# A new order list for all engines in a fused attention and RWKV kernel

## The chip, the cores and the metric

The kernel runs on one core of a Trainium2 chip. The metric is the device time of one execution in microseconds (us). A core has a matmul engine (TensorE, PE in the profile), VectorE (DVE), ScalarE (ACT), GpSimd (POOL) and SyncE (SP), which here issues all DMA transfers. Each engine runs its own list of instructions in order; engines wait for one another on semaphores.

## The reference

Two layers work on 64 sequences of 64 tokens with 256 features. The first is cross attention with 16 heads of 16 features: queries from `x`, keys and values from `ctx` and `x` together (128 keys, part of them masked), softmax, output projection, RMS norm, and an MLP with GELU. The second is an RWKV block with 32 heads of 8 features. Cut to what matters:

```python
h = concat([ctx, x], axis=1)                      # 128 keys per sequence
q, (k, v) = x @ q_w + q_b, split(h @ kv_w + kv_b)
attn = softmax(where(mask, q k^T / DH, -inf)) v   # 16 heads
a = attn @ out_w + out_b + x
x = gelu(rmsnorm(a) @ mlp_w1 + mlp_b1) @ mlp_w2 + mlp_b2 + x

xa = layernorm(x); sx = shift(xa) - xa            # RWKV, time mixing
m = einsum(tanh((xa + sx * maa_x) @ maa_w1), maa_w2)
w, k, v, r, g = mixes of xa, sx, m through their weights   # w = exp(-exp(.)), g = silu(.)
def step(s, (k, v, w, r)):                        # 64 steps, 32 heads, state 8 x 8
    a = k v^T
    return a + w * s, r (faaaa * a + s)
x = x + (groupnorm(outs) * g) @ Wo.T
xc = layernorm(x)                                 # channel mixing
x = x + sigmoid(xr2 @ fWr.T) * (relu(xk2 @ fWk.T)**2 @ fWv.T)
```

## The kernel before

The 64 sequences go in 8 groups (g = 0 to 7) of 8, so one group has 512 columns (8 sequences of 64 tokens), with features on partitions in two halves of 128. The work of a group is cut into some 190 named steps, each belonging to one engine; the text writes a step with its group, as `scan4:7`. All steps of all groups stand in one list, `RUN` (L132): 1496 entries. The function `walk` of each engine goes through this list and issues the steps that are its own, so the list sets the order on every engine: 392 steps on TensorE, 280 on ScalarE, 584 on VectorE, 144 on GpSimd and 96 on SyncE. Steps wait on semaphores for what they need, wherever they stand:

```python
def walk(steps):
    for g, name in RUN:
        if name in steps:
            steps[name](g)
```

The list also hands out the eight PSUM banks: the loop at L270 gives each use, in the order of the list, the bank whose last reader stands earliest in the list, and TensorE waits for that reader. Groups overlap: the attention of group g + 1 or g + 2 runs beside the RWKV block of group g.

The steps that matter below, with the line that the profile shows for them:

- Attention. `score0` to `score3` (TensorE, L528 and L535) make the scores of a chunk of two sequences, `max` (VectorE, L1055) their maxima, `exp` (ScalarE, L805) the exponentials with their sums, `recip` (VectorE, L1064) the reciprocals, `pnorm` (GpSimd, L1319) the division, `probT` (TensorE, L547) and `probT_out` (ScalarE, L816) the transposes, `pv` (TensorE, L561) the product with the values and `pv_out` (VectorE, L1074 and L1076) its copy to the tile `attn`. `out` (TensorE, L479) is the output projection, `resid` (VectorE, L1088) adds the residual. `v0_out` and `v1_out` (L1046) copy values.
- First layer norm: `ln1_mean`, `ln1_var` (TensorE, L573), `ln1_rstd`, `ln1_out` (ScalarE), `ln1_norm` (VectorE); then `maa1` (TensorE, L616 and L623). `ln2_` are the same for the second one; `ln2_shift` (VectorE, L1276, L1281, L1285) makes `xr2` and `sx2`, the inputs of `fr` and `fk` (TensorE, L479).
- The recurrence runs in 8 parts per group, n = 0 to 7. SyncE spreads v over partitions by DMA (`spread`, tile `vb`, two buffers), GpSimd multiplies with k (`kv`, L1351), VectorE copies the start state in (`seed`, L1215), runs the scan (`scan`, L1227) and multiplies with r (`read`, L1238), TensorE folds two parts at a time into y (`wkv0` to `wkv3`, L706). The tile `st` holds three parts, so a part waits for the fold of an earlier one. `s0_centre` (VectorE, L1199 and L1203) prepares a group's start state.
- Behind it: `add_y0`, `add_y1` (VectorE, L1194), group norm (`gvar`, `gn_rstd`, `gn_norm`, `gn_out`), `gate` (VectorE, L1251), `wo` (TensorE, L479), and at the end of the group `fv` (TensorE, L479) and `x3` (VectorE, L1292 and L1296), which makes the result that `store` writes.

Of the kernel before, what the change touches and what calls it, by code (L numbers as in the profile page):

```python
# [127 lines left out]
for _i in range(HC):  # L128
# [16 lines left out]
    "mk_add:0 dec_tanh:0 rg:0 mv_add:0 k0:2 mr_add:0 mg_scale:0 pv2_out:1 pv3_out:1 pnorm3:1 resid:1 rms:1 rr_out:0 "
    "scan0:0 mw_add:0 kv0:0 rsq_sum:1 r_u_k:0 mg_add:0 bonus_v:0 gate_g:0 read0:0 scan1:0 norm:1 v0:2 mlp1_0:1 "
    "decay_exp:0 wkv0:0 kv1:0 mlp1_1:1 v0_out:2 kv2:0 read1:0 rsq:1 scan2:0 seed3:0 spread1:0 spread2:0 rg_tanh:0 "
    "inv_rms:1 gelu0:1 spread3:0 spread4:0 gelu1:1 spread5:0 q_out:2 spread6:0 load_resid:1 spread7:0 load_keys:2 "
    "spread0:1 next_state:1 seed4:0 spread1:1 mask:2 mlp1_2:1 mlp1_3:1 wkv1:0 kv3:0 spread2:1 kv4:0 spread3:1 read2:0 "
    "mlp2_0:1 scan3:0 read3:0 k1:2 wkv2:0 score0:2 scan4:0 seed5:0 add_y0:0 read4:0 gelu2:1 seed6:0 scan5:0 read5:0 "  # L150
    "mlp2_1:1 scan6:0 kv5:0 kv6:0 k0_out:2 gelu3:1 k1_out:2 seed7:0 x1_0:1 max0:2 scan7:0 read6:0 kv7:0 spread4:1 "
    "x1_1:1 store:0 x1_sum:1 seed0:1 read7:0 v1:2 v1_out:2 ln1_mean:1 exp0:2 ln1_cent:1 ln1_sq:1 spread5:1 recip0:2 "
    "spread6:1 add_y1:0 wkv3:0 gn_sq:0 score1:2 pnorm0:2 probT0:2 ln1_var:1 gvar:0 exp1:2 max1:2 ysq_sum:0 sq1_sum:1 "
    "recip1:2 probT0_out:2 ln1_rstd:1 gn_rstd:0 probT1_out:2 score2:2 gn_out:0 pv0:2 pnorm1:2 probT1:2 max2:2 "
    "gn_norm:0 ln1_norm:1 pv1:2 gate:0 pv0_out:2 ln1_shift:1 wo:0 maa1:1 ln1_out:1 exp2:2 ln2_mean:0 pnorm2:2 x2:0 "
    "x2_sum:0 recip2:2 mix0:1 pv1_out:2 ln2_cent:0 mw0_scale:1 maa1_tanh:1 mv0_scale:1 mw1_scale:1 ln2_sq:0 mix1:1 "
# [1272 lines left out]
```

## Time and profile before

| what | value |
|---|---|
| time, median of 3 runs | 1111.02 us (1107.42 to 1113.35) |
| profiled execution | 1112.29 us, its span 1110.5 us |
| TensorE busy | 960.7 us, 87% of the span, 5032 matmuls |
| VectorE busy | 799.1 us, 72% |
| ScalarE busy | 610.1 us, 55% |
| GpSimd busy | 422.6 us, 38% |
| mean granted TensorE clock | 0.942 of full speed |

The page cuts the span in 40 equal slices of 27.8 us and gives the busy share of each engine in tenths:

```profile
PE   6799799979998899979998899969899798978244
DVE  1532549977886787965878779866996689969942
ACT  3854865497337864296634784287533884155022
PEclk9899899999999999999998899989999999989567
```

TensorE is at 9 or more tenths in many slices of the middle, dips to 6 to 8 between them once or twice per group, and falls to 2 in the end, where the clock that it is granted (PEclk) falls to 5 to 7 tenths. VectorE is full in the slices just before.

### The profile page before, as it was taken

The numbers are of one execution on the slowest core, as the hardware profiler recorded it, in microseconds if no ns is written. First come the engines' busy times: TensorE is split into PE (matmuls) and PEld (weight loads), VectorE is DVE, ScalarE is ACT, GpSimd is POOL, SyncE is SP. The second block draws the span as 40 slices with busy tenths as digits, with TensorE's granted clock in tenths as the row PEclk, the third lists the DMA queues.
The fourth block names the chain that finished last, engine by engine and source line by source line (L and its number), as shares of the span: only waits on it lengthen the run. The fifth ranks groups of instructions, "written<-read, shape, count | busy, mean of one in ns | idle before, by whom it ended". The sixth has DMA issues, their size and how long they took to land. (4 is left out here: it accounts for less than half of the span.)

```text
span 1110.5 us, 14545 instructions
## 1 busy us (share of the span) xinstructions
PE 960.7 (87%) x5032; PEld 476.4 (43%) x5032; DVE 799.1 (72%) x1062; ACT 610.1 (55%) x1677; POOL 422.6 (38%) x292
## 2 busy tenths in 40 slices
PE   6799799979998899979998899969899798978244
PEld 3645454435444543445445453434444453333011
DVE  1532549977886787965878779866996689969942
ACT  3854865497337864296634784287533884155022
POOL 0410472247242582237422463326530384235400
PEclk9899899999999999999998899989999999989567
DMA  7200144304341065123451054500750046206500
GB/s 299 70 1 1 49 57 66 62 37 53 57 65 48 1 95 78 21 68 44 60 90 48 1 67 51 104 1 2 113 79 0 2 68 88 39 8 87 76 0 19
DMA packets 28185, 60.37 MB, mean 54 GB/s; under 512 B 2928, under 2 KB 4048, under 8 KB 27728
## 3 DMA queue, kind: packets, MB, share of 16 engines
q1 hardware_dynamic: 28112, 59.45, 30.7%
q8 instruction: 40, 0.66, 0.2%
q14 instruction: 33, 0.27, 0.1%
HBM read 21.69 MB, written 4.19 MB: 23 GB/s over the span
## 5 line engine op out<-in xcount | busy, mean ns | idle before, releaser
L1351 POOL TENSOR_TENSOR st<-vb,k_sb 128x1008 f32<-128x1008 f32 x64 | 162.9, 2555 | 277.0 <-PE bank L706 188.5
L1319 POOL TENSOR_TENSOR work<-work,precip 128x512 f32<-128x512 f32 x128 | 132.8, 1063 | 290.9 <-DVE precip L1064 290.7
L805 ACT ACTIVATE work<-bank,nmax 128x128 f32<-128x128 f32 x512 | 179.1, 406 | 73.6 <-DVE nmax L1055 41.5
L1227 DVE TENSOR_TENSOR_SCAN st<-wsh,st 128x512 f32<-128x512 f32 x128 | 191.1, 1537 | 6.1 <-POOL st L1351 5.1
L805 ACT ACTIVATION_READ_ACCUMULATOR work<-bank,nmax 128x1 f32 x512 | 126.7, 247 | 0.0
L1329 POOL TENSOR_TENSOR ring<-ring,xa 128x512 f32<-128x512 f32 x80 | 100.8, 1291 | 55.0 <-DVE ring L1163 49.2
L479 PE MATMUL bank<-kT,wt 128*128 128x512 f32 x256 | 113.9, 596 | 2.0 <-DVE kT L1121 1.8
L479 PE MATMUL bank<-ring,wt 128*128 128x512 f32 x256 | 115.0, 597 | 0.1
L595 PE MATMUL bank<-work,wt 128*128 128x512 f32 x256 | 112.7, 595 | 0.0
L1055 DVE TENSOR_REDUCE nmax<-bank 128x4 f32<-128x512 f32 x128 | 79.3, 682 | 32.6 <-PE bank L535 32.5
L1238 DVE TENSOR_TENSOR st<-st,r_sb 128x1024 f32<-128x1024 f32 x64 | 98.7, 1554 | 0.5
L547 PE MATMUL bank<-con,work 128*128 128x128 f32 x512 | 77.2, 299 | 18.8 <-POOL work L1319 13.2
L840 ACT ACTIVATE work<-bank,cols 128x512 f32<-128x512 f32 x64 | 43.5, 689 | 89.0 <-PE bank L479 89.0
L479 PE MATMUL bank<-h,wt 128*128 128x512 f32 x192 | 88.9, 608 | 0.8 <-ACT qx L781 0.5
L816 ACT ACTIVATE work<-bank 128x512 f32<-128x512 f32 x128 | 68.5, 613 | 26.2 <-PE bank L547 26.1
L547 PEld LDWEIGHTS bank<-con,work 128*128 128x128 f32 x512 | 61.6, 152 | 43.7 <-POOL work L1319 31.5
L771 ACT ACT_TABLE_LOAD x60 | 77.0, 1283 | 1.1
L479 PEld LDWEIGHTS bank<-kT,wt 128*128 128x128 f32 x256 | 47.9, 190 | 64.7 <-issue 59.3
L595 PEld LDWEIGHTS bank<-work,wt 128*128 128x128 f32 x256 | 48.1, 190 | 62.5 <-issue 62.5
L479 PEld LDWEIGHTS bank<-ring,wt 128*128 128x128 f32 x256 | 47.3, 190 | 57.5 <-issue 54.5
L479 PE MATMUL bank<-xr,wt 128*128 128x512 f32 x128 | 60.5, 617 | 11.6 <-DVE xr L1281 7.5
L1064 DVE RECIPROCAL precip<-psums 128x4 f32<-128x4 f32 x128 | 19.4, 169 | 66.5 <-ACT work L805 66.2
(128 smaller groups left out, 1432.3 us busy)
## 6 DMA issues: line engine op xcount, KB each, us to landing
vb<-v_sb SPq DMA_DIRECT2D x128, 256.0 KB, 6.2
h<-in_tokens SPq DMA_DIRECT2D x8, 1024.0 KB, 5.6
x<-in_xres SPq DMA_DIRECT2D x8, 512.0 KB, 8.0
result<-xr SPq DMA_DIRECT2D x8, 512.0 KB, 7.3
wt<-in_weights SPq DMA_DIRECT2D x1, 2656.0 KB, 20.4
mask_i<-in_mask SPq DMA_DIRECT2D x8, 256.0 KB, 6.1
wt<-in_weights SPq DMA_DIRECT2D x1, 2048.0 KB, 14.8
wt<-in_weights SPq DMA_DIRECT2D x1, 1024.0 KB, 7.7
```

The costliest lines, as they stand in the source:

```text
L479: mm = nc.tensor.matmul(out_tile, weight[:, kc, c * P:(c + 1) * P], moving(kc), start=(kc == 0), stop=(kc == chunks - 1))
L547: mm = nc.tensor.transpose(tile(f"probT{ch}{r}", g)[:, i * P:(i + 1) * P], prob[:, r, i, :], const("ident"))
L595: mm = nc.tensor.matmul(tile(f"mlp{c}", g)[:, :], w("mlp2", HC)[:, kc, c * P:(c + 1) * P], hid[:, kc, :], start=(kc == 0), stop=(kc == HC ...
L771: nc.scalar.preload_act_table_set(name)
L805: e = nc.scalar.activation(prob[:, r, i, :], tile(f"score{ch}{r}", g)[:, i * KEYS:(i + 1) * KEYS], ACT.Exp, bias=nmax[:, ch % 2, r, i:i + ...
L816: nc.scalar.activation(probT[:, r, :, :].rearrange("p i q -> p (i q)"), tile(f"probT{ch}{r}", g)[:, :], ACT.Copy).then_inc(s["probT_ready" ...
L1055: nc.vector.tensor_reduce(nmax[:, ch % 2, r, :], tile(f"score{ch}{r}", g)[:, :].rearrange("p (i k) -> p i k", k=KEYS), AX.X, ALU.max, nega ...
L1227: scan = nc.vector.tensor_tensor_scan(part(g, n)[:, j, :], wsh[:, c, :, :].rearrange("p b t -> p (b t)"), part(g, n)[:, j, :], 0.0, ALU.mu ...
L1238: nc.vector.tensor_tensor(part(g, n), part(g, n), both(r_sb[:, c, :]), ALU.mult).then_inc(s["rs_ready"], 1)
L1319: nc.gpsimd.tensor_tensor(prob[:, r, :, :], prob[:, r, :, :], precip[:, ch % 2, r, :].unsqueeze(2).broadcast_to([P, CB * DC, KEYS]), ALU.m ...
L1329: nc.gpsimd.tensor_tensor(y, y, xa[:, c, :, 1:T + 1], ALU.add).then_inc(s[f"mixed_{m}"], 1)
L1351: nc.gpsimd.tensor_tensor(part(g, n).rearrange("p j (b t) -> p j b t", b=GB)[:, :, :, 1:T], spread[:, :, :, 0:T - 1], k_of, ALU.mult).then ...
```

## The change

The list `RUN` is replaced by another one with the same 1496 entries, in another order; nothing else differs, and all line numbers stay. The rules of the list hold as before: the steps' waits are the same, and the banks follow from the list. Of the steps that an engine has, the longest common subsequence of old and new order holds 313 of 392 on TensorE, 242 of 280 on ScalarE, 412 of 584 on VectorE, 130 of 144 on GpSimd and 74 of 96 on SyncE; the rest has moved, mostly by a few places. The first two lines of the list, as an example of the diff:

```diff
 RUN = [(int(g), n) for n, g in (x.split(":") for x in (
-    "k0:0 q:0 mask:0 max0:0 s0_centre:0 k1:0 k0_out:0 q_out:0 k1_out:0 score0:0 v0:0 exp0:0 v1:0 probT0:0 score1:0 "
-    "score2:0 seed0:0 seed1:0 pnorm0:0 pv0:0 recip0:0 v0_out:0 v1_out:0 probT0_out:0 probT1:0 pv1:0 score3:0 max1:0 "
...
+    "mask:0 k0:0 q:0 k1:0 q_out:0 max0:0 k0_out:0 score0:0 v0:0 k1_out:0 exp0:0 v1:0 score1:0 probT0:0 s0_centre:0 "
+    "score2:0 pv0:0 v0_out:0 pnorm0:0 recip0:0 v1_out:0 probT0_out:0 probT1:0 exp1:0 pnorm1:0 score3:0 pv1:0 pnorm2:0 "
...
```

Three places are shown as they stand on the engine's own list. The first is VectorE in the last group, from the scan of part 0 on. L1227 is a scan, L1238 a read, L1215 a seed, L1181 `gate_g:7`, L1188 `bonus_v:7`, L1292 and L1296 are `x3:6`. Before:

```order
L1227 SCALAR_TENSOR_TENSOR st<-wsh,st 128x512 x2
L1181 SCALAR_TENSOR_TENSOR g_sb<-g_sb,bank 128x512 x2
L1227 SCALAR_TENSOR_TENSOR st<-wsh,st 128x512 x4
L1238 TENSOR_TENSOR st<-st,r_sb 128x1024 x3
L1292 SCALAR_TENSOR_TENSOR sq_t<-sq_t,bank 128x512 x2
L1296 SCALAR_TENSOR_TENSOR xr<-sq_t,x 128x512 x2
L1188 TENSOR_TENSOR y<-v_sb,bank 128x1024
L1215 COPY st<-state 128x16
L1227 SCALAR_TENSOR_TENSOR st<-wsh,st 128x512 x2
```

After, from the same scan of part 0 on:

```order
L1227 SCALAR_TENSOR_TENSOR st<-wsh,st 128x512 x2
L1238 TENSOR_TENSOR st<-st,r_sb 128x1024
L1227 SCALAR_TENSOR_TENSOR st<-wsh,st 128x512 x2
L1238 TENSOR_TENSOR st<-st,r_sb 128x1024
L1227 SCALAR_TENSOR_TENSOR st<-wsh,st 128x512 x2
L1188 TENSOR_TENSOR y<-v_sb,bank 128x1024
L1215 COPY st<-state 128x16 x2
L1238 TENSOR_TENSOR st<-st,r_sb 128x1024
L1227 SCALAR_TENSOR_TENSOR st<-wsh,st 128x512 x2
```

And after, at the end of the same run, from the scan of part 6 on (L1194 are `add_y0:7` and `add_y1:7`, which stood together behind the last read before):

```order
L1227 SCALAR_TENSOR_TENSOR st<-wsh,st 128x512 x2
L1194 TENSOR_TENSOR y<-bank,y 128x512
L1215 COPY st<-state 128x16
L1238 TENSOR_TENSOR st<-st,r_sb 128x1024
L1227 SCALAR_TENSOR_TENSOR st<-wsh,st 128x512 x2
L1238 TENSOR_TENSOR st<-st,r_sb 128x1024
L1292 SCALAR_TENSOR_TENSOR sq_t<-sq_t,bank 128x512 x2
L1296 SCALAR_TENSOR_TENSOR xr<-sq_t,x 128x512 x2
L1194 TENSOR_TENSOR y<-bank,y 128x512
```

Each read moved up behind its scan, `x3:6` moved from behind the third read to behind the last, and `add_y0:7` moved ahead of the last two reads.

The second is VectorE where the second layer norm of group 0 meets the attention of group 2: L1276, L1281 and L1285 are `ln2_shift:0`, each pair of L1074 and L1076 is one `pv_out` of group 2 (chunk 2, then chunk 3), L1199 and L1203 are `s0_centre:2`, L1227 is `scan0:1` and L1238 `read0:1`. Before:

```order
L1276 TENSOR_TENSOR sx<-xa 128x512 x2
L1281 SCALAR_TENSOR_TENSOR xr<-sx,cols,xa 128x512 x2
L1285 SCALAR_TENSOR_TENSOR sx<-sx,cols,xa 128x512 x2
L1074 TENSOR_SCALAR attn<-bank,con 128x256
L1076 SCALAR_TENSOR_TENSOR attn<-bank,con,attn 128x256
L1227 SCALAR_TENSOR_TENSOR st<-wsh,st 128x512 x2
L1199 TENSOR_REDUCE s_mean<-state 128x16
L1203 SCALAR_TENSOR_TENSOR state<-s_mean,state 128x64 x2
L1074 TENSOR_SCALAR attn<-bank,con 128x256
L1076 SCALAR_TENSOR_TENSOR attn<-bank,con,attn 128x256
L1238 TENSOR_TENSOR st<-st,r_sb 128x1024
```

After:

```order
L1074 TENSOR_SCALAR attn<-bank,con 128x256
L1076 SCALAR_TENSOR_TENSOR attn<-bank,con,attn 128x256
L1276 TENSOR_TENSOR sx<-xa 128x512 x2
L1281 SCALAR_TENSOR_TENSOR xr<-sx,cols,xa 128x512 x2
L1285 SCALAR_TENSOR_TENSOR sx<-sx,cols,xa 128x512 x2
L1074 TENSOR_SCALAR attn<-bank,con 128x256
L1076 SCALAR_TENSOR_TENSOR attn<-bank,con,attn 128x256
L1199 TENSOR_REDUCE s_mean<-state 128x16
L1203 SCALAR_TENSOR_TENSOR state<-s_mean,state 128x64 x2
L1227 SCALAR_TENSOR_TENSOR st<-wsh,st 128x512 x2
L1238 TENSOR_TENSOR st<-st,r_sb 128x1024
```

`pv2_out:2` moved ahead of the shift, and `pv3_out:2`, whose result `out:2` on TensorE waits for, moved from behind the scan and the state's centring to right behind the shift.

The third is VectorE at the end of group 3: L1126 and L1098 are `x1_1:4` and `x1_sum:4`, L1215 is `seed7:3`, L1055 `max0:5`, L1227 and L1238 `scan7:3` and `read7:3`, L1064 `recip0:5`. Before:

```order
L1126 SCALAR_TENSOR_TENSOR x<-bank,cols,x 128x512
L1098 TENSOR_TENSOR t<-x 128x512
L1215 COPY st<-state 128x16
L1055 TENSOR_REDUCE nmax<-bank 128x4 x4
L1227 SCALAR_TENSOR_TENSOR st<-wsh,st 128x512 x2
L1238 TENSOR_TENSOR st<-st,r_sb 128x1024
L1064 RECIPROCAL precip<-psums 128x4 x4
```

After:

```order
L1126 SCALAR_TENSOR_TENSOR x<-bank,cols,x 128x512 x2
L1098 TENSOR_TENSOR t<-x 128x512
L1055 TENSOR_REDUCE nmax<-bank 128x4 x4
L1215 COPY st<-state 128x16
L1227 SCALAR_TENSOR_TENSOR st<-wsh,st 128x512 x2
L1238 TENSOR_TENSOR st<-st,r_sb 128x1024
L1064 RECIPROCAL precip<-psums 128x4 x4
```

`max0:5` and `seed7:3` changed places.

## Rows read from the trace of the kernel before

**Rows 1.** Stretches: busy us (and instructions) per engine, TensorE clock, DMA share, GB/s.
```profile
0.00:66.00 66.00, 46.16 (x409) 31.08 (x410) 21.09 (x61) 39.31 (x154) 16.56 (x20) 0.95 0.43 155
66.00:1007.60 941.60, 865.98 (x4519) 428.74 (x4517) 711.28 (x941) 547.60 (x1488) 384.81 (x263) 0.97 0.31 49
1007.60:1110.50 102.90, 48.55 (x108) 16.53 (x106) 66.75 (x62) 23.20 (x36) 21.21 (x9) 0.71 0.27 41
```
**Rows 2.** Timeline, TensorE, last group: start, us, line, operation, [idle before <-releaser].
```profile
1037.75 1.93 PE L706 MATMUL bank<-st,con 128*32 128x512 f32 x8 [7.49 <-DVE st L1238]
...
1058.11 1.93 PE L706 MATMUL bank<-st,con 128*32 128x512 f32 x8 [7.12 <-DVE st L1238]
```
**Rows 3.** Timeline, TensorE, the output projection of group 2.
```profile
285.30 5.40 PE L479 MATMUL bank<-attn,wt 128*128 128x512 f32 x8 [2.44 <-DVE attn L1076]
```
**Rows 4.** Timeline, TensorE, `wo` of groups 2 and 6.
```profile
492.91 3.70 PE L479 MATMUL bank<-y,wt 128*128 128x512 f32 x8 [1.17 <-DVE y L1251]
...
979.53 6.53 PE L479 MATMUL bank<-y,wt 128*128 128x512 f32 x8 [4.51 <-DVE y L1251]
```
**Rows 5.** Timeline, VectorE, last group: `x3:6`, `read4:7`, `read7:7`, `add_y0:7`.
```profile
1026.55 1.27 DVE L1292 SCALAR_TENSOR_TENSOR sq_t<-sq_t,bank 128x512 f32<-128x512 f32 x2
1027.74 5.04 DVE L1296 SCALAR_TENSOR_TENSOR xr<-sq_t,x 128x512 f32<-128x512 f32 x2
...
1039.98 3.29 DVE L1238 TENSOR_TENSOR st<-st,r_sb 128x1024 f32<-128x1024 f32 x1
...
1056.83 1.23 DVE L1238 TENSOR_TENSOR st<-st,r_sb 128x1024 f32<-128x1024 f32 x1
1057.97 0.68 DVE L1194 TENSOR_TENSOR y<-bank,y 128x512 f32<-128x512 f32 x1
```
**Rows 6.** One line of all groups, L1296: ns min/median/max.
```profile
L1296 DVE SCALAR_TENSOR_TENSOR xr<-sq_t,x x16: 678/684/2802, 302.0 to 1106.3; 128x512 f32<-128x512 f32 x16
```
**Rows 7.** Timeline, GpSimd, last group: kv products of parts 3 and 4.
```profile
1027.18 5.05 POOL L1351 TENSOR_TENSOR st<-vb,k_sb 128x1008 f32<-128x1008 f32 x2 [8.38 <-issue]
```
**Rows 8.** Timeline, VectorE, ahead of `out:2`.
```profile
276.89 3.97 DVE L1227 TENSOR_TENSOR_SCAN st<-wsh,st 128x512 f32<-128x512 f32 x2
...
281.18 3.15 DVE L1203 SCALAR_TENSOR_TENSOR state<-s_mean,state 128x64 f32<-128x64 f32 x2
...
284.76 0.48 DVE L1076 SCALAR_TENSOR_TENSOR attn<-bank,con,attn 128x256 f32<-128x256 f32 x1
```
**Rows 9.** Timeline, TensorE, last fold of group 3.
```profile
598.73 1.17 PE L706 MATMUL bank<-st,con 128*32 128x512 f32 x8 [2.96 <-DVE st L1238]
```
**Rows 10.** Timeline, VectorE, ahead of that fold.
```profile
590.48 2.31 DVE L1215 COPY st<-state 128x16 f32<-128x16 f32 x1
592.69 2.47 DVE L1055 TENSOR_REDUCE nmax<-bank 128x4 f32<-128x512 f32 x4
```
**Rows 11.** Timeline, TensorE, first fold of group 5.
```profile
801.33 1.06 PE L706 MATMUL bank<-st,con 128*32 128x512 f32 x8 [2.06 <-DVE st L1238]
```
**Rows 12.** Timeline, VectorE, `max1:0` in the start.
```profile
36.90 2.48 DVE L1055 TENSOR_REDUCE nmax<-bank 128x4 f32<-128x512 f32 x4 [1.42 <-PE bank L535]
```
**Rows 13.** Timeline, TensorE, `pv2:1` and `wo:0`.
```profile
141.93 1.08 PE L561 MATMUL bank<-work,v_tok 128*32 128x128 f32 x32
...
238.89 3.70 PE L479 MATMUL bank<-y,wt 128*128 128x512 f32 x8 [0.96 <-DVE y L1251]
```
**Rows 14.** Timeline, ScalarE, ahead of `exp0:7`.
```profile
855.00 1.28 ACT L771 ACT_TABLE_LOAD   x1
856.29 0.69 ACT L853 ACTIVATE t<-bank,eps_ln 128x512 f32<-128x512 f32 x1
```
**Rows 15.** Timeline, VectorE, end of `pv3_out:5`.
```profile
662.30 0.48 DVE L1076 SCALAR_TENSOR_TENSOR attn<-bank,con,attn 128x256 f32<-128x256 f32 x1
```
**Rows 16.** DMA issues of v: KB each, median us from issue to landing.
```profile
vb<-v_sb SPq DMA_DIRECT2D x128, 256.0 KB, 6.2
```
**Rows 17.** Waits: us in total, times, longest.
```profile
POOL st L1351 <- DMA vb<-v_sb: 65.1, 17, 12.0
```

232 rows, old and new, of the table RUN are left out of this document.

## The prediction

> **What bounds the kernel now.** I read three views: a table of stretches, then the timelines of TensorE and VectorE at the places where TensorE stands still, then the orders of both lists beside them. The table of stretches [rows 1] cuts the span in three. In the middle, from 66 to 1007.6 us, TensorE is busy 865.98 of 941.60 us: that stretch is bound by TensorE, and idle there is 75.6 us. In the start it idles 66.00 - 46.16 = 19.8 us, and in the end 102.90 - 48.55 = 54.4 us, where VectorE is the busiest engine with 66.75 us and TensorE is granted 0.71 of its full clock. So a new order can pay in two ways: it fills or shortens TensorE's idle time, or it shortens VectorE's run of work in the last group. An idle stretch costs twice, since TensorE comes back at its lower clock: the wkv fold of the last group takes 1.93 us each time after 7 us of idle [rows 2], and the eight 512-column matmuls of `out:2` take 5.40 us after 2.44 us of idle [rows 3], where the same eight of `wo:2` take 3.70 us [rows 4].
>
> The profiled execution took 1112.29 us, 1.27 above the median of the runs (1111.02). I make the sum against the former and take 1.27 off for the forecast. The change adds no instruction and takes none away, so every term is a wait or a place in a queue. A step is named with its group, as `scan4:7`.
>
> **The last group's run on VectorE.** Before, VectorE has no idle time from the LN2 shift to `read7:7` (its rows there carry no wait), which ends at 1058.06, and TensorE's last fold starts 0.05 us later [rows 2, 5]. Of that run the change takes out `x3:6` (two gating and two adding instructions of the group before) and puts it behind `read7:7`; it brings in `add_y0:7`, 0.68 us, which stood behind `read7:7`. `x3:6` held 1.27 + 5.04 us [rows 5], of which its own part is 1.27 + 2 x 0.684 = 2.64 us by the median of its adding instruction over all groups [rows 6]. The rest, some 3.7 us, is time in which two kv products of GpSimd ran (5.05 us for two) [rows 7]. The neighbours show the same: `read4:7` takes 3.29 us where `read7:7` takes 1.23 [rows 5]. The kv products are not removed, and the scans and reads that now stand there have two inputs in SBUF as well. I therefore take the 2.64 us and let the rest fall on the next instruction. That `x3` now stands behind `read7:7` costs little, since VectorE waits there for the fold of 1.93 us [rows 2]: 2.64 + 0.05 - 1.98 leaves about 0.7 us over. Sum: -2.64 + 0.68 + 0.7 = **-1.3 us**. The ends: -6.31 + 0.68 + 0.7 = -4.9 if nothing else pays for the kv products, and +0.7 if the run is held by the kv products instead and only the tail behind it counts.
>
> The Trainium skill, page "SBUF — State Buffer", section "Who interferes with whom", speaks of this: GpSimd and VectorE share one pair of ports, held for a whole instruction, and a VectorE instruction with two SBUF inputs is shut out by a GpSimd instruction that reads SBUF. By that rule the 3.7 us pass to another instruction of the run and the term is -1.3; by a reading in which the long 5.04 us belong to `x3` itself it would be -4.9. The trace agrees with the rule as far as the two reads show it (3.29 and 1.23 us).
>
> **Group 1 under group 2.** TensorE waits 2.44 us for `pv3_out:2` and then runs `out:2` in 5.40 us [rows 3]. On VectorE `pv3_out:2` ends at 285.24; ahead of it stand `scan0:1` (3.97 us) and `s0_centre:2` (3.15 us for its second half) [rows 8]. After, it stands right behind the LN2 shift, ahead of both, so that its inputs are done while TensorE is still in `fk:0` and `fr:0`: the wait of 2.44 us goes, and 5.40 - 3.70 = 1.70 us of low clock with it, **-4.1 us**. Late next are `scan0:1` and `read0:1`, by 1 us, with the fold they feed behind `out:2` and `fv:0` on TensorE, which cover it. The other end is 0, if another step in that place waits as long.
>
> **Other idle places.** End of group 3: the fold `wkv3:3` waits 2.96 us for `read7:3` [rows 9]; ahead of that stands `seed7:3`, a copy of 2.31 us because it starts beside a kv product, and then `max0:5` of 2.47 us [rows 10]. After, `max0:5` goes first, and the seed comes when the kv product is over; I take half of the seed's time, **-1.2** (0 to -2.96). Group 5: `fv:4` stands ahead of `wkv0:5`, which waited 2.06 us [rows 11], but `pv3_out:6` now stands behind `scan0:5`, the pattern that cost 2.44 us above: **-1.5** (-2.06 to +2.4). Start: `score1:0` goes ahead of `probT0:0`, and VectorE's `max1:0` waited 1.42 us for it [rows 12]: **-1.2** (0 to -1.42). Group 2: `gn_out:2` goes ahead of `probT1_out:4` on ScalarE, and `wo:2`, which waited 1.17 us, ahead of `pv1:4` [rows 4]: **-1.0** (0 to -1.17). Group 6: `add_y0:6` comes earlier, `gate:6` ahead of `ln1_norm:7`, and `wo:6` waited 4.51 us [rows 4]; most of that wait is a chain through ScalarE that keeps its steps, so **-1.0** (0 to -4.51).
>
> **What gets worse.** `rk:0` goes ahead of `pv2:1` on TensorE: it waits for `mk_add:0`, and `pv2:1` (1.08 us [rows 13]) no longer fills that wait: **+1.1** (0 to 1.1). `pv0_out:2`, two VectorE instructions of some 0.48 us each [rows 8], goes ahead of `gate:0`, for which `wo:0` waited 0.96 us [rows 13]: **+0.9** (0 to 1.0). On ScalarE `ln1_rstd:6` with its table load (1.28 + 0.69 us for the load and the first half [rows 14]) moves behind `exp0:7`, ahead of `probT0_out:7`, `gn_out:5` and `ln1_out:6`, which release `wo:5` and `maa1:6`: **+1.0** (0 to 2.6, twice the load). `out:5` goes ahead of `fr:3` and `fk:3`, while `pv3_out:5` still stands behind the LN2 shift of group 3 and ended at 662.78 [rows 15]; TensorE would be free for `out:5` at 661.4 or so: **+1.4** (0 to 3.1, which is 1.4 and the 1.70 us of low clock above).
>
> Sum: -1.3 - 4.1 - 1.2 - 1.5 - 1.2 - 1.0 - 1.0 = -11.3; +1.1 + 0.9 + 1.0 + 1.4 = +4.4; together -6.9 us. 1112.29 - 6.9 = 1105.4, and against the median 1111.02 - 6.9 = **1104.1 us**. With all terms at their good end (-4.9 - 4.1 - 2.96 - 2.06 - 1.42 - 1.17 - 4.51, losses 0) it is -21.1, 1090; with all at their bad end (+0.7 + 2.4 + 1.1 + 1.0 + 2.6 + 3.1) it is +10.9, 1122. Edits that I cost at nothing (masks, seeds, gelu and q copies, mixing weights, loads of residuals and keys) move within stretches where their engine has idle time and TensorE goes on with dense steps that are ready; where that cover is gone they cost up to their own length, which the bad end has room for.
>
> **The rivals.** *Nothing moves*: each starved phase keeps the same TensorE steps and is bound by the ScalarE chain from the exponentials to the two layer norms, so that what one place gives the next takes. For it: 4.4 of 11.3 us are already offset, and of the 54.4 us of idle in the end I find 1.3. Against it: the 4.1 us of `out:2` stand in a stretch where TensorE was short of nothing else. Time 1109 to 1114.
>
> *The middle shrinks broadly*: with all engines' lists made anew, every group's idle of 75.6 / 7 = 10.8 us loses some 2 us beside the terms above, and low clock with it, in all -14 more: about 1090. For it: idle of 1 to 3 us is in all groups, and some of it comes with low clock. Against it: apart from small swaps, the set of TensorE's steps between two layer-norm waits is the same.
>
> *Slower through the v spreads*: on SP's queue `spread5` moves ahead of `spread4` in group 2, `spread4` ahead of `spread3` in groups 1, 3, 4 and 5, and `spread6` ahead of `spread5` in group 3. A spread that goes first waits for a later kv product, since there are two buffers, and the one behind it is held in the queue with it; its landing of 6.2 us [rows 16] then falls after that wait. GpSimd waits 65.1 us on these transfers already [rows 17]. It decides from the point where VectorE reaches `scan4` before `kv4` is there. With three such places on the path, 3 x 6.2 = 18.6 us: 1104.1 + 18.6 = 1123. Against it: the next kv product mostly waits for a fold, not for its spread.
>
> *The change doesn't do what it says*: neither the wait ahead of `out:2` nor the run of the last group shortens. Then -4.1 and -1.3 fall out: 1109.5.
>
> **How the numbers follow.** A measurement of this kernel tells about 0.5% from no change, 5.6 us: below 1105.5 is faster, above 1116.6 slower. Forecast 0.43, spread over 1098 to 1110, two thirds of it below 1105.5 (0.29 faster, 0.14 same); nothing moves 0.17 (same); the middle shrinks 0.19 (faster); the spreads 0.17 (slower); the change doesn't do what it says 0.04 (same). Faster 0.48, same 0.35, slower 0.17. The likeliest is 1104; the likeliest case alone has 1098 to 1110. The range of 1089 to 1120 holds the forecast, both same cases, two thirds of the shrinking middle and some of the slower one.
>
> **What would show it.** `out:2` without a wait and at 3.7 us; the last group's reads and scans ending some 2 us earlier relative to the LN2 shift, and `x3:6` of 2.6 to 2.8 us behind `read7:7`; `wkv3:3` waiting less than 2 us; `wo:0` and `rk:0` a microsecond later beside their predecessors; `out:5` with a wait of 1 to 3 us. The prediction is wrong if TensorE's idle in the middle falls by more than 15 us or rises, or if the scans of groups 1 to 5 wait for kv products.

## The result and the profile after

The kernel with the new list took 1108.19 us, the median of 20 runs (1104.01 to 1113.46), beside 1111.83 us for 20 runs of the kernel before (1104.59 to 1115.62). The ratio is 0.9968, with a 95% interval of 0.9954 to 0.9983: 3.6 us faster, between 1.9 and 5.1. The forecast was 1104 us, 6.9 us below the median of before. The direction was right and the size half of what was said; the time lies in the band that the prediction called no change.

The page of the new kernel, its span, busy times and three lines of slices:

```profile
span 1105.1 us, 14533 instructions
...
PE 958.4 (87%) x5032; PEld 472.2 (43%) x5032; DVE 787.1 (71%) x1062; ACT 611.2 (55%) x1679; POOL 426.6 (39%) x292
...
PE   5889799989999799979998899978999799978444
...
DVE  0542548977977777876888769667887779969942
...
PEclk9899899989999999999999999999999999988767
```

TensorE is busy 2.3 us less. VectorE is busy 12 us less, as much as its scans alone lost (L1227, 191.1 us before and 179.1 now in the page's groups); its other changes cancel. The last slices show a clock of 7, 6 and 7 tenths, before 5, 6 and 7.

The same three stretches as in [rows 1] (stretch, its length, busy us and instructions of TensorE, its weight loads, VectorE, ScalarE and GpSimd, then TensorE's granted clock, DMA share, GB/s):

```profile
0.00:66.00 66.00, 46.85 (x408) 30.79 (x408) 21.10 (x61) 38.58 (x154) 16.70 (x20) 0.95 0.42 155
66.00:1007.60 941.60, 861.58 (x4518) 423.97 (x4518) 702.82 (x943) 552.05 (x1496) 389.63 (x264) 0.97 0.31 49
1007.60:1105.10 97.50, 49.99 (x106) 17.45 (x106) 63.19 (x61) 20.52 (x31) 20.26 (x9) 0.73 0.26 41
```

Against [rows 1] the last stretch lost 5.4 us; TensorE's idle time there fell from 54.4 to 97.50 - 49.99 = 47.5 us. Those are single executions, though, and the runs below show how far one execution stands from the next. So the places are read one by one.

**The place of the largest term.** On TensorE `out:2`, which waited 2.44 us and ran 5.40 us before [rows 3], in the new kernel, and the step `mlp1_0:2` (with the one behind it) some 16 us later:

```profile
288.04 3.60 PE L479 MATMUL bank<-attn,wt 128*128 128x512 f32 x8
...
304.40 7.13 PE L479 MATMUL bank<-kT,wt 128*128 128x512 f32 x16 [2.11 <-DVE kT L1121]
```

The wait ahead of `out:2` is gone and the eight matmuls take 3.60 us, as forecast. But `mlp1_0:2`, which had no wait before, now stands still for 2.11 us, for `norm:2` on VectorE (tile `kT`, L1121). VectorE in the same place:

```profile
277.51 3.50 DVE L1285 SCALAR_TENSOR_TENSOR sx<-sx,cols,xa 128x512 f32<-128x512 f32 x2
...
297.64 3.43 DVE L1296 SCALAR_TENSOR_TENSOR xr<-sq_t,x 128x512 f32<-128x512 f32 x2
301.00 1.21 DVE L1188 TENSOR_TENSOR y<-v_sb,bank 128x1024 f32<-128x1024 f32 x1
302.13 2.22 DVE L1121 TENSOR_TENSOR kT<-qx,v_tok 128x1024 f32<-128x1024 f32 x1
```

`x3:0` (the second line is its second half) and `bonus_v:1` (L1188) stand ahead of `norm:2`; in the list before, `norm:2` stood ahead of both. And the last part of the LN2 shift (L1285) takes 3.50 us instead of 1.42, while a kv product of GpSimd runs beside it (277.99 to 280.46); `fk:0` reads it and, moved ahead of `fr:0`, waits for it (shown with the second execution below).

**The last group.** VectorE from the end of the LN2 shift to `add_y1:7`:

```profile
1008.75 3.35 DVE L1285 SCALAR_TENSOR_TENSOR sx<-sx,cols,xa 128x512 f32<-128x512 f32 x2
1012.02 4.46 DVE L1227 TENSOR_TENSOR_SCAN st<-wsh,st 128x512 f32<-128x512 f32 x2
...
1025.65 3.34 DVE L1238 TENSOR_TENSOR st<-st,r_sb 128x1024 f32<-128x1024 f32 x1
...
1035.84 1.18 DVE L1215 COPY st<-state 128x16 f32<-128x16 f32 x1
...
1038.06 4.46 DVE L1227 TENSOR_TENSOR_SCAN st<-wsh,st 128x512 f32<-128x512 f32 x2
...
1046.52 1.65 DVE L1215 COPY st<-state 128x16 f32<-128x16 f32 x1
...
1051.58 1.23 DVE L1238 TENSOR_TENSOR st<-st,r_sb 128x1024 f32<-128x1024 f32 x1
1052.72 1.28 DVE L1292 SCALAR_TENSOR_TENSOR sq_t<-sq_t,bank 128x512 f32<-128x512 f32 x2
1053.92 1.28 DVE L1296 SCALAR_TENSOR_TENSOR xr<-sq_t,x 128x512 f32<-128x512 f32 x2
1055.12 0.68 DVE L1194 TENSOR_TENSOR y<-bank,y 128x512 f32<-128x512 f32 x1
```

The run from `scan0:7` to the end of `read7:7` takes 1052.81 - 1012.02 = 40.8 us, before 1058.06 - 1012.03 = 46.0. `x3:6`, 6.31 us in [rows 5], takes 2.5 us behind it. Two us of that are given back ahead of it: the last part of the LN2 shift takes 3.35 us, before 1.41.

### The profile page after: what moved, and what is told of

The parts are those of the page before. It is cut to its first block and busy times, and to the rows that moved or that the text cites. A ratio compares the mean times of both kernels' runs of the same rounds, so it can differ in the third digit from the quotient of the medians.

```text
span 1105.1 us, 14533 instructions
## 1 busy us (share of the span) xinstructions
PE 958.4 (87%) x5032; PEld 472.2 (43%) x5032; DVE 787.1 (71%) x1062; ACT 611.2 (55%) x1679; POOL 426.6 (39%) x292
## 5 line engine op out<-in xcount | busy, mean ns | idle before, releaser
L1351 POOL TENSOR_TENSOR st<-vb,k_sb 128x1008 f32<-128x1008 f32 x64 | 168.6, 2645 | 275.7 <-PE bank L706 181.7
L1319 POOL TENSOR_TENSOR work<-work,precip 128x512 f32<-128x512 f32 x128 | 130.5, 1042 | 280.5 <-DVE precip L1064 280.3
L805 ACT ACTIVATE work<-bank,nmax 128x128 f32<-128x128 f32 x512 | 179.1, 407 | 66.8 <-DVE nmax L1055 33.3
L1227 DVE TENSOR_TENSOR_SCAN st<-wsh,st 128x512 f32<-128x512 f32 x128 | 179.1, 1441 | 14.3 <-POOL st L1351 11.9
L1055 DVE TENSOR_REDUCE nmax<-bank 128x4 f32<-128x512 f32 x128 | 79.3, 681 | 27.1 <-PE bank L535 27.0
L1238 DVE TENSOR_TENSOR st<-st,r_sb 128x1024 f32<-128x1024 f32 x64 | 94.3, 1480 | 0.8
L840 ACT ACTIVATE work<-bank,cols 128x512 f32<-128x512 f32 x64 | 42.9, 690 | 85.6 <-PE bank L479 85.5
L547 PE MATMUL bank<-con,work 128*128 128x128 f32 x512 | 71.8, 286 | 11.2 <-POOL work L1319 5.4
L479 PE MATMUL bank<-xr,wt 128*128 128x512 f32 x128 | 64.2, 648 | 12.8 <-DVE xr L1281 11.1
L547 PEld LDWEIGHTS bank<-con,work 128*128 128x128 f32 x512 | 58.0, 146 | 33.1 <-POOL work L1319 20.8
L1064 DVE RECIPROCAL precip<-psums 128x4 f32<-128x4 f32 x128 | 19.0, 168 | 68.6 <-ACT work L805 68.6
```

Source lines behind the costliest of these rows:

```text
L479: mm = nc.tensor.matmul(out_tile, weight[:, kc, c * P:(c + 1) * P], moving(kc), start=(kc == 0), stop=(kc == chunks - 1))
L547: mm = nc.tensor.transpose(tile(f"probT{ch}{r}", g)[:, i * P:(i + 1) * P], prob[:, r, i, :], const("ident"))
L805: e = nc.scalar.activation(prob[:, r, i, :], tile(f"score{ch}{r}", g)[:, i * KEYS:(i + 1) * KEYS], ACT.Exp, bias=nmax[:, ch % 2, r, i:i + ...
L1055: nc.vector.tensor_reduce(nmax[:, ch % 2, r, :], tile(f"score{ch}{r}", g)[:, :].rearrange("p (i k) -> p i k", k=KEYS), AX.X, ALU.max, nega ...
L1227: scan = nc.vector.tensor_tensor_scan(part(g, n)[:, j, :], wsh[:, c, :, :].rearrange("p b t -> p (b t)"), part(g, n)[:, j, :], 0.0, ALU.mu ...
L1238: nc.vector.tensor_tensor(part(g, n), part(g, n), both(r_sb[:, c, :]), ALU.mult).then_inc(s["rs_ready"], 1)
```

## The experiments

All kernels below have the same steps as before, in another order; all ratios are to the kernel before. To find where the gain lies, the first four join the two lists where they have the same entries on both sides: at position 579 (`mlp2_1:3`, about 460 us), 1231 (about 880 us) and 1353 (`ln1_cent:7`, about 970 us).

**e1_tail.** The new order from `ln1_cent:7` on.

```diff
+RUN = before[:1353] + new[1353:]
```

> The list of before up to the mean-subtraction of the first layer norm of group 7 (ln1_cent:7), the new list's order from there on. Theory 1 (the two traces' drift is real, place by place): from mlp2_1:7 to the last fv:7 the new trace gains 3.6 us, so 3 to 4 us faster than before (ratio 0.9965 to 0.9973), with the LN2 shift of group 6 about 9.4 us long and the run from scan0:7 to read7:7 about 41 us instead of 46. Theory 2 (the prediction's terms): wo:6 -1.0 and the last group -1.3, so 2.3 us faster, run of 44 us. Theory 3 (drift between two single profiles is scatter): the run keeps 46 us and the ratio is 1.000.

Measured: 0.9981 (0.9958 to 1.0004). The time alone can't tell theory 1 from 2, but the profile does: the LN2 shift took 9.24 us, and the run from `scan0:7` to `read7:7` 1052.66 - 1011.80 = 40.9 us. Both come back as in the new kernel, so the change in the last group is real, its gain some 3 us from the LN2 shift on.

**e2_early.** The new order up to `mlp2_1:3`.

```diff
+RUN = new[:579] + before[579:]
```

> The new list's order up to mlp2_1:3 (about 466 us), the order of before from there on. Theory 1: the new trace is 2.9 us late by then, so 2 to 3 us slower than before (1.002 to 1.003), with out:2 at 3.6 us and no wait, but a wait of about 2 us ahead of mlp1_0:2. Theory 2: -1.2 -4.1 +1.1 +0.9, so 3.3 us faster (0.997). Theory 3: 1.000.

Measured: 1.0044 (1.0019 to 1.0070), slower. `out:2` runs 3.60 us without a wait, and `mlp1_0:2` waits 2.11 us, as theory 1 said. The prediction's terms for this part, -3.3 us, fall. About 2 us are the joint itself: `wkv2:2` stands there and waits 2.24 us, with at most 0.25 in either list.

**e3_middle** and **e4_late.** The new order between the joints, and from the first joint to the end.

```diff
+RUN = before[:579] + new[579:1231] + before[1231:]
```

> The new list's order from mlp2_1:3 to the second layer norm's mean of group 5 (ln2_mean:5, about 880 us), the order of before ahead of it and behind it. Theory 1: the new trace gains some 5 to 6 us there, so 4 to 6 us faster (0.995 to 0.9965); most of it at the end of group 3, where wo:3 runs at full clock (3.7 us, before 5.37). Theory 2: -1.0 -1.2 -1.5 +1.4 +1.0, so 1.3 us faster (0.999). Theory 3: 1.000.

```diff
+RUN = before[:579] + new[579:]
```

> The order of before up to mlp2_1:3, the new list's order from there on: what the new list would be without its early part. Theory 1: -5.5 -3 = 8 to 9 us faster than before (0.992 to 0.993), so faster than the new list as a whole (0.9968). Theory 2: -1.3 -2.3 = 3.6 us faster (0.9968), slower than the new list would be by the prediction. Theory 3: 1.000.

Measured: 0.9973 (0.9953 to 0.9994) and 0.9981 (0.9964 to 0.9999). The interval of e3_middle holds theory 1 in part and theory 2 as well, so it doesn't tell them apart. e4_late falls short of theory 1 and agrees with theory 2 (0.9968): it is not faster than the new list. The drift between two single traces that theory 1 used is thus no safe measure, and the profiles say why. The order up to `mlp2_1:3` is the same in before, e1_tail, e3_middle and e4_late. `out:2` on TensorE in e1_tail:

```profile
284.71 5.40 PE L479 MATMUL bank<-attn,wt 128*128 128x512 f32 x8 [2.40 <-DVE attn L1076]
```

And in e4_late:

```profile
286.28 3.70 PE L479 MATMUL bank<-attn,wt 128*128 128x512 f32 x8 [2.40 <-DVE attn L1076]
```

The wait is 2.40 us in both, and behind it the same matmuls take 5.40 us in the one and 3.70 us in the other. The granted clock over `out:2` (the number behind GpSimd's count) in before, where it took 5.40 us too:

```profile
285.30:289.80 4.50, 4.50 (x7) 1.94 (x8) 2.04 (x2) 1.62 (x3) 0.20 (x1) 0.62 0.79 93
```

And in e4_late:

```profile
286.28:289.90 3.62, 3.62 (x9) 1.71 (x10) 2.02 (x2) 1.65 (x3) 0.18 (x1) 1.00 0.91 102
```

0.62 is a mix of the two levels, mostly half of full clock, which sets in just behind the start of `out:2`, and then full; 1.00 is full clock all through. This wait comes back in all six executions of the old order (2.40 to 2.58 us); the lower clock behind it comes in three of them.

**s1_out2.** One step of the list of before moved: the prediction's largest term alone.

```diff
-pv2_out:2 scan0:1 s0_centre:2 pv3_out:2 read0:1
+pv2_out:2 pv3_out:2 scan0:1 s0_centre:2 read0:1
```

> The list of before with one VectorE step moved: pv3_out:2 right behind pv2_out:2, ahead of scan0:1 and s0_centre:2 (the PSUM banks stay those of before). Theory 1 (the prediction's term alone): the wait of 2.44 us ahead of out:2 goes and out:2 runs 3.6 to 3.7 us; norm:2 is not delayed, so mlp1_0:2 waits for nothing; 4.1 us against a profile of before in which out:2 took 5.40, 2.4 us against one in which it took 3.70, as it did in two of four executions of this order; ratio 0.997 to 0.998. Theory 2 (the wait moves on): TensorE waits instead for the fold or for norm:2 further on, and the place is worth nothing; 1.000.

Measured: 0.9960 (0.9940 to 0.9980), 4.4 us faster, as much as the whole new list gains or more (3.6; the two intervals overlap). TensorE at `out:2` and `mlp1_0:2`:

```profile
284.86 3.60 PE L479 MATMUL bank<-attn,wt 128*128 128x512 f32 x8
...
297.76 3.60 PE L479 MATMUL bank<-kT,wt 128*128 128x512 f32 x8
```

No wait ahead of either. Theory 1 stands: the term of -4.1 us is about what this move is worth when the steps around it keep their places.

**s2_max0.** One step moved: the end of group 3.

```diff
-seed7:3 max0:5 scan7:3 read7:3
+max0:5 seed7:3 scan7:3 read7:3
```

> The list of before with one VectorE step moved: max0:5 ahead of seed7:3 (banks as before). Theory 1: the wait ahead of wkv3:3 falls from 2.96 to 1.8 us, and from there to maa1:4 another 0 to 3 us go, by whether the clock of wo:3, pv1:5 and probT1:5 falls in that execution; 1 to 3 us, ratio 0.997 to 0.999. Theory 2 (the gain of the new list at the end of group 3 was a lucky clock): the wait falls by 1.2 us and nothing else changes; 0.999. Theory 3: nothing; 1.000.

Measured: 0.9969 (0.9949 to 0.9989), 3.4 us faster (1.2 to 5.7). The fold on TensorE, which waited 2.96 us in [rows 9]:

```profile
598.88 1.06 PE L706 MATMUL bank<-st,con 128*32 128x512 f32 x8 [1.90 <-DVE st L1238]
```

The wait fell by 1.06 us. Theory 1's rest, a shorter idle time that keeps the clock up, agrees with the time but is not shown by it: the interval reaches down to 1.2.

**s3_x3.** One step moved: `x3:6` alone, behind the last read.

```diff
-read2:7 x3:6 bonus_v:7 ... read7:7 add_y0:7
+read2:7 bonus_v:7 ... read7:7 x3:6 add_y0:7
```

> The list of before with one VectorE step moved: x3:6 from behind read2:7 to behind read7:7 (banks handed out anew, which touches only the end). Theory 1 (the prediction's working: the kv products shut out the next instruction instead): the run from scan0:7 to read7:7, 46.0 us before, takes 43.4, x3:6 takes 2.5 us at its end, and the end comes 1.9 us earlier; ratio 0.998. Theory 2 (the long 5.04 us belong to x3): the run takes 39.8 us and the end comes 5.6 us earlier; 0.995. Theory 3: reads and seeds of the old order wait longer for kv products and the run keeps 46 us; 1.000 or above.

Measured: 0.9994 (0.9973 to 1.0014). The time can't tell 2 us from nothing, but VectorE's rows tell the theories apart:

```profile
1026.58 1.22 DVE L1188 TENSOR_TENSOR y<-v_sb,bank 128x1024 f32<-128x1024 f32 x1 [2.13 <-PE bank L693]
1027.72 1.61 DVE L1215 COPY st<-state 128x16 f32<-128x16 f32 x1
...
1052.15 1.23 DVE L1238 TENSOR_TENSOR st<-st,r_sb 128x1024 f32<-128x1024 f32 x1
1053.30 1.28 DVE L1292 SCALAR_TENSOR_TENSOR sq_t<-sq_t,bank 128x512 f32<-128x512 f32 x2
1054.49 1.29 DVE L1296 SCALAR_TENSOR_TENSOR xr<-sq_t,x 128x512 f32<-128x512 f32 x2
```

`x3:6` takes 2.5 us behind `read7:7`; the run takes 1053.38 - 1009.89 = 43.5 us, as theory 1 said (43.4), and not 39.8. The 3.8 us by which `x3:6` had been too long did not go: 2.13 us are now a wait of `bonus_v:7` for TensorE, and the seed behind it takes 1.61 us instead of 0.17.

**s4_mended.** The new list with five steps put back.

```diff
-score2:2 gvar:0            +gvar:0 score2:2
-rk:0 pv2:1                 +pv2:1 rk:0
-x3:0 bonus_v:1 norm:2      +norm:2 x3:0 bonus_v:1
-x3:4 seed3:5 read2:5 v0_out:7  +v0_out:7 x3:4 seed3:5 read2:5
-r_u_k:7 kv2:7              +kv2:7 r_u_k:7
```

> The new list with five steps put back or moved (banks as in the new list): gvar:0 ahead of score2:2, pv2:1 ahead of rk:0, norm:2 ahead of x3:0, v0_out:7 right behind norm:6, kv2:7 ahead of r_u_k:7. Theory 1 (the new list lost its gain at these places): gn_rstd:0 no longer waits for gvar:0, 1.4 us at wo:0; the wait of 2.11 us ahead of mlp1_0:2 goes; the 0.6 us in mlp1_0:6 go; the LN2 shift of group 6 takes 7.3 instead of 9.45 us, which gives 0 to 2 us at the end; pv2:1 covers a wait only if score3:1 no longer takes 1.0 us for its bank, so 0 to 1. In all 4 to 6 us faster than the new list, ratio to before 0.992 to 0.993. Theory 2 (the early loss is spread over many places): 1 to 2 us faster than the new list, 0.995 to 0.996.

Measured: 0.9993 (0.9972 to 1.0014), no faster than the new list: both theories fall. Some of the repairs did what they should, and the time came back elsewhere; `gvar:0` and `pv2:1`, put back, now wait 1.76 and 0.60 us themselves. VectorE at `norm:2` and the first half of `x3:0`:

```profile
299.25 1.23 DVE L1121 TENSOR_TENSOR kT<-qx,v_tok 128x1024 f32<-128x1024 f32 x1 [3.78 <-ACT v_tok L831]
300.40 1.28 DVE L1292 SCALAR_TENSOR_TENSOR sq_t<-sq_t,bank 128x512 f32<-128x512 f32 x2
```

TensorE there, in the second half of `v0:3`:

```profile
301.73 3.57 PE L512 MATMUL bank<-wt,h 128*128 128x256 f32 x8 [2.23 <-DVE sq_t L1292]
```

`norm:2` is done 3.9 us earlier than in the new kernel's trace (2.8 us, counted from `rk:1` in each), but TensorE now waits 2.23 us in `v0:3`, the step ahead of `mlp1_0:2`: its second PSUM bank is the one that `x3:0` (L1292) reads, and `x3:0` came later. With the banks that the new list hands out it could not have both; in before and s1_out2 the same step gets another bank. In the last group, with `kv2:7` first:

```profile
1013.41 1.42 DVE L1285 SCALAR_TENSOR_TENSOR sx<-sx,cols,xa 128x512 f32<-128x512 f32 x2
1014.75 4.42 DVE L1227 TENSOR_TENSOR_SCAN st<-wsh,st 128x512 f32<-128x512 f32 x2
1019.20 2.11 DVE L1238 TENSOR_TENSOR st<-st,r_sb 128x1024 f32<-128x1024 f32 x1
1021.23 3.42 DVE L1227 TENSOR_TENSOR_SCAN st<-wsh,st 128x512 f32<-128x512 f32 x2
```

The LN2 shift is short again (1.42 us in its last part), and `read0:7` and `scan1:7` pay 0.9 and 1.1 us instead: the time that one instruction no longer lost beside GpSimd's product, the next two lost.

**b1_three** and **b2_late_out2.** The two single moves with the new end, and the first single move with the new list from `mlp2_1:3` on.

```diff
+RUN = before[:1353] + new[1353:]      # and pv3_out:2 behind pv2_out:2, max0:5 ahead of seed7:3
```

> Before with three things together: pv3_out:2 behind pv2_out:2, max0:5 ahead of seed7:3, and the new list's order from ln1_cent:7 on. Theory 1 (the three gains lie on the path one behind the other and add up): 0.9960, 0.9969 and 0.9981 give 0.991, 1102 to 1103 us, faster than both kernels. Theory 2 (a gain at one place is given back at a later one): 0.996 to 0.997, as each alone.

```diff
+RUN = before[:579] + new[579:]        # and pv3_out:2 behind pv2_out:2
```

> The order of before up to mlp2_1:3 with pv3_out:2 behind pv2_out:2, the new list's order from there on (e4_late and s1_out2 together). Theory 1: 0.9981 x 0.9960 = 0.994, 2 to 3 us faster than the new list: the early part of the new list is what it lost. Theory 2: 0.997 or above, no faster than the new list.

Measured: 0.9935 (0.9911 to 0.9959) with a median of 1103.80 us, and 0.9949 (0.9928 to 0.9971) with 1105.13 us. The product of the three single ratios is 0.991, and each of them is uncertain by 0.002. b1_three agrees with it within that and not with theory 2, so the three gains add up at least in the main. b2_late_out2 agrees with theory 1, though its interval just reaches the 0.997 of theory 2. b1_three is clearly faster than before. Its interval ends just below the new list's ratio of 0.9968, whose own interval begins at 0.9954: it is probably faster than the new list too.

**a2_again.** The new list once more.

> The new list again, for a second profile of the same program. Theory 1 (waits come back, low clock is a matter of the execution): waits ahead of fk:0 (0.97), mlp1_0:2 (2.11), out:5 (1.57), and in q:6 (1.38) come back within 0.2 us, while steps such as wo:3 (3.70) or mlp1_0:7 (5.40) change between about 3.7 and 5 to 6 us. Theory 2: every duration comes back within 0.2 us.

Measured: 1104.95 us. TensorE at `fk:0`, `out:2` and `mlp1_0:2` in this execution:

```profile
276.06 3.70 PE L479 MATMUL bank<-sx,wt 128*128 128x512 f32 x8 [0.97 <-DVE sx L1285]
...
283.04 3.60 PE L479 MATMUL bank<-attn,wt 128*128 128x512 f32 x8
...
299.40 7.13 PE L479 MATMUL bank<-kT,wt 128*128 128x512 f32 x16 [2.11 <-DVE kT L1121]
```

These waits come back to the hundredth. The time of `wo:3` does not. In the new kernel's first profile:

```profile
619.76 3.70 PE L479 MATMUL bank<-y,wt 128*128 128x512 f32 x8 [2.02 <-DVE y L1251]
```

And in this one:

```profile
614.95 5.40 PE L479 MATMUL bank<-y,wt 128*128 128x512 f32 x8 [2.06 <-DVE y L1251]
```

Theory 1 stands for the waits that it names. Not every wait comes back so: `wo:2` in the old order waits 1.17 us in three executions (3.70 us long) and 2.3 to 2.5 us in three others (5.40 to 6.72 us long).

## Why the prediction was right in direction and wrong in size

With twelve profiles (all but s4_mended's), each stretch of the program was executed several times in the old order and in the new one. The table gives its mean length on TensorE, from the start of one step to the start of another, and in brackets the shortest and longest and how many executions. Executions in which a single move or a joint of the two lists changes the stretch are left out.

| stretch, start to start | term | forecast | old order | new order | difference |
|---|---|---|---|---|---|
| start to `mlp2_1:0` | start | -1.2 | 97.6 (96.5 to 98.2, 9) | 97.5 (96.6 to 98.0, 3) | -0.1 |
| to `rv:0` | `rk:0` | +1.1 | 50.3 (49.2 to 51.6, 9) | 49.9 (49.8 to 50.1, 3) | -0.4 |
| `mlp2_1:1` to `maa1:1` | `wo:0` | +0.9 | 34.2 (33.2 to 35.8, 9) | 35.3 (33.4 to 37.1, 3) | +1.1 |
| `rk:1` to `mlp1_1:2` | `out:2` | -4.1 | 43.4 (42.5 to 44.2, 6) | 43.4 (43.4 to 43.4, 3) | 0.0 |
| `mlp2_1:3` to `maa1:3` | group 2, `wo:2` | -1.0 | 38.7 (36.9 to 41.2, 6) | 36.3 (36.3 to 36.4, 5) | -2.3 |
| `maa1:3` to `mlp2_1:4` | none | 0 | 85.5 (85.3 to 85.6, 7) | 86.9 (86.4 to 87.3, 5) | +1.5 |
| `mlp2_1:4` to `maa1:4` | end of group 3 | -1.2 | 41.4 (40.0 to 43.2, 5) | 39.6 (38.2 to 40.3, 5) | -1.8 |
| `maa1:4` to `mlp2_1:5` | `out:5` | +1.4 | 93.1 (92.8 to 93.7, 7) | 94.7 (94.5 to 95.3, 5) | +1.6 |
| `mlp2_1:5` to `mlp2_1:6` | group 5 | -1.5 | 119.1 (118.3 to 120.1, 7) | 118.5 (115.9 to 121.6, 5) | -0.6 |
| `mlp2_1:6` to `maa1:6` | group 6, ScalarE | +1.0 | 35.8 (34.9 to 36.5, 7) | 37.5 (35.6 to 38.7, 5) | +1.7 |
| `maa1:6` to `mlp2_1:7` | none | 0 | 85.4 (84.6 to 86.5, 7) | 86.5 (85.6 to 87.5, 4) | +1.1 |
| `mlp2_1:7` to `maa1:7` | `wo:6` | -1.0 | 24.9 (24.2 to 25.1, 5) | 24.5 (24.2 to 24.7, 6) | -0.4 |
| `maa1:7` to the end of `fv:7` | last group | -1.3 | 118.9 (118.2 to 119.2, 5) | 116.3 (115.4 to 117.9, 6) | -2.6 |

Each stretch holds the same steps of TensorE in both orders. The one of group 5 is not cut at `maa1:5`, since `pv1:6` stands ahead of it in the new order and behind it in the old one.

**The step that failed most** is the term of `out:2`, -4.1 us, which came out as 0.0. Its first half held: the wait of 2.44 us went and `out:2` runs at full clock. The sentence that failed is the one on what is late next. It named the scan, the read and the fold, and said that `out:2` and `fv:0` cover them. It missed `norm:2`, put behind `x3:0` and `bonus_v:1` in the same place of the list, for which TensorE waits 2.11 us, and `fk:0`, moved ahead of `fr:0`, which waits 0.97 us for the long LN2 shift. The two waits come back in all three executions that have the new order here, and together they make up 3.1 of the 3.6 us that the stretch falls short of s1_out2. So the other end that the prediction gave for this term (0, if another step waits as long) is what came. That the price was right and the cover was not is shown by s1_out2: the move alone took the stretch to 39.8 us, 3.6 below the old mean, in all three kernels that have it, and the time 4.4 us down. Putting `norm:2` ahead again doesn't give it back in the new list: in s4_mended the stretch is 45.1 us, with the wait in `v0:3`. The price itself counted the 1.70 us of low clock in full; three of six executions of the old order have it (44.2 us) and three don't (42.5 to 42.7).

**The edits costed at nothing** are the second miss. Two stretches without a term became longer, by 1.5 and 1.1 us; in the second `out:7` waits 1.22 us, before 0.18. Waits without a term stand in two others as well: in the stretch of group 5 `wkv3:4` waits where it did not before, and inside the stretch of `out:5` the step `q:6` stands still in its middle for a PSUM bank that `v0_out:6` reads, behind `norm:5` on VectorE (the first two rows, `out:5` first; the third is `wkv3:4`):

```profile
661.53 3.70 PE L479 MATMUL bank<-attn,wt 128*128 128x512 f32 x8 [1.57 <-DVE attn L1076]
...
685.83 1.98 PE L479 MATMUL bank<-h,wt 128*128 128x512 f32 x4 [1.38 <-DVE v_tok L1046]
...
727.74 1.07 PE L706 MATMUL bank<-st,con 128*32 128x512 f32 x8 [1.98 <-DVE st L1238]
```

The prediction looked at what the moved steps wait for and not at the banks, which the list hands out too.

**Mis-sized but right in direction.** The last group gave 2.6 us instead of 1.3. The move of `x3:6` itself was sized well: s3_x3 shortened the way from the LN2 shift to the end of `add_y1:7` from 56.0 to 54.3 us, 1.7. But the way to that number was not quite the one told: of the 3.8 us that were to fall on the next instruction, 2.1 became a wait for TensorE, so that the sum fits is in part luck. The rest of the gain goes with a difference that the rows show and no run tests alone: in the new order short seed copies meet GpSimd's products and get 1.0 to 1.5 us longer, where scans and reads of the old order lost 2.1 each. The Trainium skill, page "SBUF — State Buffer", section "Who interferes with whom", which the prediction weighed, says that a VectorE instruction with two inputs in SBUF contends with a GpSimd instruction that reads SBUF. The trace agrees, with 3.34 us for a read beside the products and 1.23 for one without. Group 2 (-2.3 for -1.0) and the end of group 3 (-1.8 for -1.2) gained more than forecast, group 5 (-0.6 for -1.5) and `wo:6` (-0.4 for -1.0) less. At the end of group 3 the wait itself fell as forecast, from 2.96 to 1.77 us. In group 5 the wait of 2.06 us ahead of `wkv0:5` went, and the 1.98 us of `wkv3:4` came. In group 2 the old order varies between 36.9 and 41.2 us and the new one not at all (36.3 to 36.4), with the wait ahead of `wo:2` gone in its trace (1.17 us, now 0.10). That the clock stays up because of this is not shown: in s4_mended `wo:2` waits 0.10 us and takes 5.40.

**Near the forecast.** `out:5` waits 1.57 us (1.4 forecast); this term held. Where other terms came near, the path was not the one named, and the nearness is luck. The stretch of the ScalarE move in group 6 became 1.7 us longer (1.0), but `wo:5` waits 1.73 us now and 1.93 before, and `maa1:6` for nothing in either order; new are 1.06 us in `v1:7`, for a bank that `exp0:7` reads, and 0.78 us ahead of `score0:7`. `wo:0` waits 0.96 us in either order, so that its cost (0.9) did not come; the 1.1 us of its stretch lie inside the scatter, and putting `gvar:0` back (s4_mended) left the stretch at 37.1 us. `rk:0`, which was to wait a microsecond more, waits for nothing now; a new wait of 0.96 us stands ahead of `score3:1`, for a bank, and the stretch kept its length within the scatter. The term of the start came out as nothing: VectorE's wait in `max1:0` fell from 1.42 to 0.50 us, but TensorE gained nothing by it.

**The rival with the v spreads** showed at the place that it named. In group 2, where `spread5` went ahead of `spread4`, VectorE reaches `scan4:2` before `kv4:2` is there:

```profile
441.83 4.45 DVE L1227 TENSOR_TENSOR_SCAN st<-wsh,st 128x512 f32<-128x512 f32 x2 [5.00 <-POOL st L1351]
```

GpSimd's waits for these transfers grew from the 65.1 us of [rows 17] to (78.3 us in a2_again):

```profile
POOL st L1351 <- DMA vb<-v_sb: 89.1, 18, 13.0
```

But the price did not come: TensorE had dense steps to do, `wkv2:2` waited for nothing, and the stretch from `mlp2_1:2` to `mlp2_1:3` kept its length (128.2 us old, 128.1 and 128.2 in the two executions of the new list).

**The signs of being wrong** that the prediction named both came. TensorE's idle time in the middle did not fall but rose, from 75.6 us to 941.60 - 861.58 = 80.0 (80.8 in a2_again). And scans of groups 1 to 5 wait for kv products. All such waits of scans (us in total, times, longest), before, of which both stand in groups 1 to 5:

```profile
DVE st L1227 <- POOL st L1351: 5.1, 2, 2.9
```

And in the new kernel, of which four do:

```profile
DVE st L1227 <- POOL st L1351: 11.9, 5, 5.0
```

The terms with a forecast sum to -3.8 us in the table (-6.9 forecast), the two others and the rest of the program to +2.5, together -1.3 us. The timed difference is -3.6 us, -5.1 to -1.9. The scatter of the rows gives their sum a standard error of 2.4 us, so the two don't contradict each other, and the table can't say where the 2.3 us between them lie; that stays open.

## What to carry to other kernels

When a list is made anew, look behind each wait that goes for the steps that the same edit pushed back, and for the buffers that the order hands out: here one moved step was worth 4.4 us alone (0.9960) and nothing inside the full list, and two single moves with the new end (0.9935) gave more than the full list (0.9968). A wait in a trace often comes back to a tenth of a microsecond in the next execution; the low clock behind it may not, so price it by several profiles. Before trusting a sum over a whole list, sum the same stretches over several profiles of either order, and see that a stretch holds the same steps in both.

## What the runs showed of the hardware

After the same idle of 2.40 us TensorE's eight matmuls of `out:2` took 5.40 us in one execution and 3.70 in another (mean granted clock 0.62 where they took 5.40 in before, 1.00 where they took 3.70); in three of six executions of one order the clock fell. After 2.02 and 2.06 us of idle in the new order `wo:3` took 3.70 and 5.40 us. Each such place moves a single execution by 1.7 us; over 20 runs the kernel before took 1104.6 to 1115.6 us. And a VectorE copy of 16 columns, 0.15 to 0.18 us elsewhere in the same run, takes 1.2 to 2.3 us beside a GpSimd product, against 3.3 us for a read of two inputs that takes 1.23 alone.
